# Attention on one core: single-bank maxima, three banks for each kind of scores, and context products for two key tiles in a row

## The chip, the cores and the metric

The kernel runs on one core of a Trainium2 chip. The metric is the device time of one execution in microseconds. A core has TensorE (matrix products, which land in the eight PSUM banks), VectorE, ScalarE, GpSimd and SyncE, each with its own instruction stream; they meet at semaphores. In rows of the profile PE is the product and PEld the load of its weights.

## The reference, cut to what matters

Input x is 8 batches of 512 rows of 128 numbers. A feed-forward part with eight experts (two chosen per row) stands before and after an attention part; only the attention part is touched here.

```python
x = x + 0.5 * ffn(layernorm(x))
y = layernorm(x)                       # 8 x 512 x 128
Q, K, V = heads(y @ Wq + bq), heads(y @ Wk + bk), heads(y @ Wv + bv)   # 16 heads of 8
scores = einsum('bhqd,bhkd->bhqk', Q, K) * scale
attn = softmax(scores, axis=-1)        # over 512 keys
ctx = einsum('bhqk,bhkd->bhqd', attn, V)
x = x + ctx @ Wo + bo
x = x + 0.5 * ffn(layernorm(x))
```

## The kernel before

The streams are written by hand: each engine has its function (`pe_attention`, `act_attention`, `dve_attention`, `pool_attention`, `sp_attention`), and waits are explicit. Nothing is scheduled by a tool, so the order in the code is the order on the engine.

Attention runs in rounds t = -2 to 9 of 64 steps (`STEPS` = 4 groups of heads x 4 tiles of 128 rows x 4 heads). Rounds 2 to 5 are two turns of a loop of two rounds; the others are written out (`LOOP`, `steps`). In the tables here round 1 is t = 0, so round 3 is t = 2. In step s of round t:

- `scores_t` (L934) makes the transposed scores of one head, 128 keys by 512 queries, into one of two banks (`ST_BANK`). ScalarE's `prob` (L1026) takes the exponential into `probs`, a ring of eight 128x512 tiles.
- `scores` (L923) makes the untransposed scores of one head, 128 queries by 512 keys, half a round ahead, into one of four banks (`S_BANK`). They serve for the maximum over keys alone: VectorE's `maxima` (L1089) reduces two neighbouring banks at once, 128x1024 to 128x2, after both products. The maxima are split in two parts (`max_parts`, L1098 and L1100), transposed on TensorE (`nmaxT`, L968), copied (L1119) and sent by DMA into rows of the query stack `q_st`, so that the transposed product subtracts them.
- `context` (L946) multiplies four tiles of `probs` with the values, four products in two passes each, into the context bank: eight records in a row, called a context block below. It comes once per four steps, at steps 5, 9, ... and at step 1 for the last of the round before. After four blocks ScalarE's `context_out` (L1031) copies the bank.
- `misc` work is done at the steps that the table `MISC` names, through one bank: transposes of the context (`turn`, L973) at steps 10, 26, 43, 58, the output product `o` (L981) at 18, `v` and `xT` at 28 and 31, q and k at 35 and 46 (L994, then ScalarE L1051 and L1063, then VectorE L1141), logits, count and `rT` of the second expert part at 2, 50 and 62.

Beside this VectorE adds the first expert rows (L759), and does the statistics and norms of both layer norms and the routing of the second expert part. `entry_ahead` says which product of `scores` belongs to a step. A `scores` pair waits until the maxima of the pair two before are done (`s_read`), a `scores_t` until the exponential two before is done (`probs` semaphore). The banks are: 0 and 1 transposed scores, 2 to 5 scores, 6 context, 7 the small products.

Of the kernel before, what the change touches and what calls it, by code (L numbers as in the profile page):

```python
# [27 lines left out]
P = 128  # L28
# [26 lines left out]
def macaron(nc, x_in, Wq, bq, Wk, bk, Wv, bv, Wo, bo, Wg, W1, b1, W2, b2, Ws1, bs1, Ws2, bs2, out):  # L55
# [39 lines left out]
    with ctx:  # L95
# [78 lines left out]
        RING = 8  # L174
        probs = sb("probs", [P, RING, SEQ])
# [696 lines left out]
        ST_BANK, S_BANK, CTX_BANK, MISC_BANK = 0, 2, 6, 7  # L872
# [41 lines left out]

        def pe_attention(pe):
            def scores(b, j):
# [11 lines left out]
            def scores_t(b, s):  # L928
# [4 lines left out]
                wait(pe, at["probs"], STEPS * b + s - 1)  # L933
                pe.matmul(bank[:, ST_BANK + s % 2, :], k_st[:, g, r, kt * P:(kt + 1) * P],  # L934
                          q_st[:, g, :], start=True, stop=True).then_inc(at["st_ps"], 1)

            def context(b, par, q):
# [7 lines left out]
                for r in range(R):  # L945
                    mm = pe.matmul(heads(bank, r, RP)[:, CTX_BANK, :], v_st[:, par, kt, g * R + r, :],  # L946
                                   probs[:, (R * q + r) % RING, :], start=kt == 0, stop=kt == QT - 1)
# [49 lines left out]
            def round_(t, par, half):  # L997
                for s in range(STEPS):
                    if exists(t, BATCH):
                        scores_t(t, s)  # L1000
# [21 lines left out]
        def act_attention(act):  # L1022
            def prob(b, s):
# [41 lines left out]
            def round_(t, par, half):  # L1065
                for s in range(STEPS):
                    if s == 4 and exists(t - 1, BATCH):
                        context_out(t - 1, G - 1)
                    if s % (QT * R) == 4 and s > QT * R and exists(t, BATCH):
                        context_out(t, s // (QT * R) - 1)  # L1070
                    if exists(t, BATCH):
                        prob(t, s)
# [10 lines left out]
        def dve_attention(dve):  # L1083
            def maxima(b, j):

                g, qt, r = j // (QT * R), j // R % QT, j % R
                dve.wait_ge(at["s_ps"], STEPS // 2 * b + j // 2 + 1)
                slot2 = S_BANK + j % 4 - 1
                dve.tensor_reduce(nmax[:, g % 2, r - 1:r + 1, qt], bank[:, slot2:slot2 + 2, :],  # L1089
                                  AX.X, ALU.max, negate=True).then_inc(at["s_read"], 1)  # L1090

            def max_parts(b, g):
# [3 lines left out]
                dve.wait_ge(at["s_read"], 2 * QT * (n + 1))  # L1096
# [47 lines left out]
            def round_(t, par, half):  # L1144
                for s in range(STEPS):
# [26 lines left out]
                    if s % 4 in (0, 3):  # L1172
                        j = s - 1 if s % 4 == 0 else s - 2
                        ahead, of = entry_ahead(t, j)
                        if exists(ahead, BATCH):
                            maxima(ahead, of)
                            if of % (QT * R) == QT * R - 1:
                                max_parts(ahead, of // (QT * R))
# [22 lines left out]
        def sp_attention(sp):  # L1201
            def stack(b, par, g):
# [10 lines left out]
                elif g >= 2:  # L1213
                    sp.wait_ge(at["s_ps"], QT * R // 2 * (g - 2) + 1)
# [193 lines left out]
```

## Time and profile before

| | us |
|---|---|
| median of 3 runs (1119.91 to 1120.9) | 1120.41 |
| profiled execution | 1123.19 |
| its span | 1121.4 |
| attention stage, first to last transposed-scores product | 364.8 to 858.1 |
| TensorE busy in the span | 959.7 |
| VectorE busy | 850.1 |
| ScalarE busy | 706.3 |

The profile is one execution. Busy time is the union of an engine's records; records of neighbouring instructions can overlap, so that a full engine's starts stand closer than its durations say. Idle time before an instruction is put down to what released it. The eight rounds of the stage take 61.5, 62.0, 62.1, 63.3, 70.3, 62.8, 57.1 and 54.2 us; the first three and the sixth are alike, the fifth holds the loop's turn, the last two have less work.

### The profile page before, as it was taken

Reading aid. Unit: us, or ns where it says so; the run is one execution under the profiler, and the core shown is the slowest. Engines: PE = TensorE matmul, PEld = TensorE weight load, DVE = VectorE, ACT = ScalarE, POOL = GpSimd, SP = SyncE. Lnnn points to the kernel's source line nnn. Section 1 sums busy time; section 2 is a strip of 40 time slices with the busy share of each in tenths; the row PEclk is TensorE's granted clock in tenths of the full one; section 3 lists DMA queues with packets and bytes.
Section 4 is the critical chain, followed back from the end, with each engine's and each line's share of the span. In section 5 each row is a group of like instructions: output and inputs, shape, how many; then the busy total and the mean of one; then the engine's idle time right before and its main releaser. Section 6 shows DMA issues by size and latency. Waiting matters only on the chain. (4 is left out here: it accounts for less than half of the span.)

```text
span 1121.4 us, 19017 instructions
## 1 busy us (share of the span) xinstructions
PE 959.7 (86%) x4864; PEld 622.4 (55%) x4864; DVE 850.1 (76%) x1941; ACT 706.3 (63%) x1232; POOL 440.6 (39%) x443
## 2 busy tenths in 40 slices
PE   2789599999327899999999899999997579999986
PEld 2667377777213444455454545555543467777764
DVE  5867589999236778788787778878872569999868
ACT  0456478888211566666666566667665368888884
POOL 2777348888710000101302013130303616888840
PEclk9989789999756999999999899999999689999998
DMA  6113434454123213131413113131100344555325
GB/s 178 49 46 128 119 104 150 151 157 145 45 69 106 80 35 110 35 96 33 129 35 102 46 35 114 32 110 34 54 3 20 112 121 137 152 161 162 105 84 172
DMA packets 86883, 105.33 MB, mean 94 GB/s; under 512 B 14552, under 2 KB 52568, under 8 KB 86808
## 3 DMA queue, kind: packets, MB, share of 16 engines
q1 hardware_dynamic: 76824, 83.90, 25.2%
q0 software_dynamic: 9984, 20.60, 5.4%
q8 instruction: 27, 0.44, 0.2%
q14 instruction: 48, 0.39, 0.1%
HBM read 62.41 MB, written 41.45 MB: 93 GB/s over the span
## 5 line engine op out<-in xcount | busy, mean ns | idle before, releaser
L1026 ACT ACTIVATE sb_probs<-banks 128x512 f32<-128x512 f32 x512 | 289.3, 598 | 166.0 <-PE banks L934 156.4
L1089 DVE TENSOR_REDUCE sb_nmax<-banks 128x2 f32<-128x1024 f32 x256 | 305.5, 1218 | 28.6 <-PE banks L923 23.2
L934 PE MATMUL banks<-sb_xb,sb_xT 128*128 128x512 f32 x512 | 235.4, 462 | 8.3 <-ACT sb_probs L1026 6.9
L795 POOL DMA_INDIRECT expert_rows<-sb_y_rows,sb_result_i x184 | 196.8, 1070 | 50.3 <-issue 49.9
L923 PE MATMUL banks<-sb_xT,sb_xb 128*128 128x512 f32 x512 | 197.8, 426 | 20.5 <-DVE sb_nmax L1089 19.5
L706 DVE TENSOR_TENSOR sb_h_lo<-banks,sb_h_hi 128x512 fp32r<-128x512 f32 x248 | 165.4, 686 | 44.9 <-ACT sb_h_hi L409 44.2
L934 PEld LDWEIGHTS banks<-sb_xb,sb_xT 128*128 128x128 f32 x512 | 97.0, 190 | 154.5 <-ACT sb_probs L1026 137.3
L409 ACT ACTIVATE sb_h_hi<-banks 128x512 fp32r<-128x512 f32 x248 | 148.7, 599 | 13.7 <-PE banks L296 1.8
L470 POOL TENSOR_SCALAR sb_vare<-sb_mv 128x4 f32<-128x4 f32 x24 | 5.6, 232 | 354.6 <-DVE sb_mv L463 354.4
L946 PE MATMUL banks<-sb_probs,sb_v_st 128*32 128x512 f32 x1024 | 137.1, 607 | 6.1 <-ACT sb_ctx_raw L1031 3.9
L403 ACT ACTIVATE banks<-banks,sb_b_col 128x512 f32<-128x512 f32 x184 | 122.5, 666 | 30.7 <-PE banks L296 19.6
L923 PEld LDWEIGHTS banks<-sb_xT,sb_xb 128*128 128x128 f32 x512 | 100.4, 198 | 56.4 <-DVE sb_nmax L1089 35.6
L772 POOL DMA_INDIRECT sorted_rows<-sb_y_rows,sb_row_i x64 | 62.4, 976 | 97.6 <-DVE sb_row_i L541 80.4
L294 PE MATMUL banks<-sb_xb,sb_w_hi 128*128 128x512 f32 x184 | 85.7, 466 | 11.0 <-DVE sb_w_lo L690 5.5
L786 POOL TENSOR_TENSOR sb_w_lo<-sb_w_raw,sb_w_hi 128x512 fp32r<-128x512 f32 x46 | 59.8, 1300 | 57.8 <-DVE sb_w_hi L696 57.1
L295 PE MATMUL banks<-sb_xb,sb_w_hi 128*128 128x512 f32 x184 | 74.5, 405 | 0.0
L296 PE MATMUL banks<-sb_xb,sb_w_lo 128*128 128x512 f32 x184 | 74.1, 403 | 0.0
L772 POOL DMA_INDIRECT sorted_rows<-sb_xn,sb_row_i x64 | 62.8, 982 | 27.8 <-issue 17.9
L294 PE MATMUL banks<-sb_h_hi,sb_w_hi 128*128 128x512 f32 x184 | 73.2, 398 | 0.1
L296 PE MATMUL banks<-sb_h_hi,sb_w_lo 128*128 128x512 f32 x184 | 73.0, 397 | 0.0
L295 PE MATMUL banks<-sb_h_lo,sb_w_hi 128*128 128x512 f32 x184 | 72.3, 393 | 0.0
L403 ACT ACTIVATE banks<-banks,sb_bs_col 128x512 f32<-128x512 f32 x64 | 42.4, 662 | 25.4 <-PE banks L296 24.6
(169 smaller groups left out, 1536.9 us busy)
## 6 DMA issues: line engine op xcount, KB each, us to landing
sb_w_raw<-in_L_ffn_W_dram SPq DMA_DIRECT2D x92, 256.0 KB
sb_x_rows<-sorted_rows SPq DMA_DIRECT2D x46, 260.0 KB
sb_picked<-expert_rows SPq DMA_DIRECT2D x16, 512.0 KB, 4.7
sb_xb<-q_stacks SPq DMA_DIRECT2D x32, 192.0 KB
sb_xT<-k_stacks SPq DMA_DIRECT2D x128, 48.0 KB
sorted_rows<-sb_no_tokens SPq DMA_DIRECT2D x16, 260.0 KB, 2.5
q_stacks<-sb_qk_hi SPq DMA_DIRECT2D x14, 256.0 KB
k_stacks<-sb_qk_hi SPq DMA_DIRECT2D x14, 256.0 KB
```

Source lines behind the costliest of these rows:

```text
L294: pe.matmul(o, wh, xh, start=first, stop=False)
L295: pe.matmul(o, wh, xl, start=False, stop=False)
L296: return pe.matmul(o, wl, xh, start=False, stop=last)
L403: act.activation(bank[:, H_BANK + c, :], bank[:, H_BANK + c, :], ACT.Relu, bias=bias)\
L409: act.activation(h_hi[:, c, :], bank[:, H_BANK + c, :], ACT.Copy).then_inc(s["h_hi"], 1)
L706: dve.tensor_tensor(h_lo[:, c, :], bank[:, H_BANK + c, :], h_hi[:, c, :].bitcast(F32), ALU.subtract)\
L795: pool.indirect_dma_start(ys, bass.IndirectOffsetOnAxis(ap=result_i[:, par, j:j + 1], axis=0), y_rows[:, par, j, 0:D], None).then_inc(s["s ...
L923: mm = pe.matmul(bank[:, S_BANK + j % 4, :], q_st[:, g, qt * P:(qt + 1) * P], k_st[:, g, r, :], start=True, stop=True)
L934: pe.matmul(bank[:, ST_BANK + s % 2, :], k_st[:, g, r, kt * P:(kt + 1) * P], q_st[:, g, :], start=True, stop=True).then_inc(at["st_ps"], 1)
L946: mm = pe.matmul(heads(bank, r, RP)[:, CTX_BANK, :], v_st[:, par, kt, g * R + r, :], probs[:, (R * q + r) % RING, :], start=kt == 0, stop= ...
L1026: act.activation(probs[:, s % RING, :], bank[:, ST_BANK + s % 2, :], ACT.Exp).then_inc(at["probs"], 1)
L1089: dve.tensor_reduce(nmax[:, g % 2, r - 1:r + 1, qt], bank[:, slot2:slot2 + 2, :], AX.X, ALU.max, negate=True).then_inc(at["s_read"], 1)
```

## The change

- `maxima` reduces one bank per instruction, 128x512 to 128x1, one in each step. `s_ps` and `s_read` count singles.
- Banks 0 to 2 hold transposed scores, 3 to 5 scores; a product goes to bank (step + parity of the round) mod 3 (`third`). `scores_t` waits for the exponential three before, `scores` for the maximum three before (`freed`).
- `scores` runs in the same step as its `scores_t`, one per step, where it came none, one or two per step.
- `context` runs twice in a row once per eight steps, at steps 10, 18, ... and at step 2 for the last two of the round before.
- The ring has 16 tiles: ten in `probs` and two each in `w1_raw`, `w2_raw` and `yT`, which the expert parts use before and after. `context_out` comes one step earlier.

```diff
-        RING = 8
-        probs = sb("probs", [P, RING, SEQ])
+        RING = 16
+        probs = sb("probs", [P, 10, SEQ])
...
-        ST_BANK, S_BANK, CTX_BANK, MISC_BANK = 0, 2, 6, 7
+        ST_BANK, S_BANK, CTX_BANK, MISC_BANK = 0, 3, 6, 7
...
+        def ring(s):
+            i = s % RING
+            return probs[:, i, :] if i < 10 else (w1_raw, w2_raw, yT)[(i - 10) // 2][:, i % 2, :]
+        def third(par, j):
+            return (j + par) % 3
+        def freed(par, b, j):
+            return STEPS * b + j - (1 if par == 0 and j < 2 else 2)
...
-                if j % 2 == 0:
-                    wait(pe, at["s_read"], STEPS // 2 * b + j // 2 - 1)
-                mm = pe.matmul(bank[:, S_BANK + j % 4, :], q_st[:, g, qt * P:(qt + 1) * P], k_st[:, g, r, :],
-                               start=True, stop=True)
-                if j % 2:
-                    mm.then_inc(at["s_ps"], 1)
+                wait(pe, at["s_read"], freed(par, b, j))
+                pe.matmul(bank[:, S_BANK + third(par, j), :], q_st[:, g, qt * P:(qt + 1) * P], k_st[:, g, r, :],
+                          start=True, stop=True).then_inc(at["s_ps"], 1)
...
-                wait(pe, at["probs"], STEPS * b + s - 1)
-                pe.matmul(bank[:, ST_BANK + s % 2, :], k_st[:, g, r, kt * P:(kt + 1) * P],
+                wait(pe, at["probs"], freed(par, b, s))
+                pe.matmul(bank[:, ST_BANK + third(par, s), :], k_st[:, g, r, kt * P:(kt + 1) * P],
...
-                    for j in {0: (s - 1,), 1: (), 2: (s - 2,), 3: (s - 2, s - 1)}[s % 4]:
-                        ahead, of = entry_ahead(t, j)
-                        if exists(ahead, BATCH):
-                            scores(ahead, of)
-                    if s == 1 and exists(t - 1, BATCH):
-                        context(t - 1, 1 - par, G * QT - 1)
-                    if s % R == 1 and s > R and exists(t, BATCH):
-                        context(t, par, s // R - 1)
+                    ahead, of = entry_ahead(t, s)
+                    if exists(ahead, BATCH):
+                        scores(ahead, par if s + 2 * QT * R < STEPS else 1 - par, of)
+                    if s % (2 * R) == 2:
+
+                        b, q, of_par = (t, s // R, par) if s > 2 else (t - 1, G * QT, 1 - par)
+                        if exists(b, BATCH):
+                            context(b, of_par, q - 2)
+                            context(b, of_par, q - 1)
...
-                wait(act, at["pv_ps"], G * QT * b + s // R - 1)
-                act.activation(probs[:, s % RING, :], bank[:, ST_BANK + s % 2, :], ACT.Exp).then_inc(at["probs"], 1)
+                wait(act, at["pv_ps"], G * QT * b + (s - RING) // R + 1)
+                act.activation(ring(s), bank[:, ST_BANK + third(par, s), :], ACT.Exp).then_inc(at["probs"], 1)
...
-                dve.wait_ge(at["s_ps"], STEPS // 2 * b + j // 2 + 1)
-                slot2 = S_BANK + j % 4 - 1
-                dve.tensor_reduce(nmax[:, g % 2, r - 1:r + 1, qt], bank[:, slot2:slot2 + 2, :],
+                dve.wait_ge(at["s_ps"], STEPS * b + j + 1)
+                dve.tensor_reduce(nmax[:, g % 2, r:r + 1, qt], bank[:, S_BANK + third(par, j):S_BANK + third(par, j) + 1, :],
                                   AX.X, ALU.max, negate=True).then_inc(at["s_read"], 1)
...
-                    if s % 4 in (0, 3):
-                        j = s - 1 if s % 4 == 0 else s - 2
-                        ahead, of = entry_ahead(t, j)
-                        if exists(ahead, BATCH):
-                            maxima(ahead, of)
+                    ahead, of = entry_ahead(t, s)
+                    if exists(ahead, BATCH):
+                        maxima(ahead, par if s + 2 * QT * R < STEPS else 1 - par, of)
```

The change adds lines, so L934 becomes L944, L923 L935, L946 L956, L968 L978, L973 L983, L1089 L1097.

TensorE, end of round t = 1, steps 55 to 58, up to the transpose of the context (sb_xb and sb_xT are the query and key stacks, L934 the transposed scores, L923 the scores, L946 the context). Before:

```order
L934 MATMUL banks<-sb_xb,sb_xT 128x512 [waits probs_att]
L923 MATMUL banks<-sb_xT,sb_xb 128x512
L923 MATMUL banks<-sb_xT,sb_xb 128x512 [waits s_read_att]
L934 MATMUL banks<-sb_xb,sb_xT 128x512 [waits probs_att]
L923 MATMUL banks<-sb_xT,sb_xb 128x512
L934 MATMUL banks<-sb_xb,sb_xT 128x512 [waits probs_att]
L946 MATMUL banks<-sb_probs,sb_v_st 32x512 [waits probs_att]
L946 MATMUL banks<-sb_probs,sb_v_st 32x512 x3
L934 MATMUL banks<-sb_xb,sb_xT 128x512 [waits probs_att]
L923 MATMUL banks<-sb_xT,sb_xb 128x512 [waits s_read_att]
L973 MATMUL banks<-sb_ident,sb_ctx_raw 128x128 [waits ctx_raw_att,nmaxT_att]
L973 MATMUL banks<-sb_ident,sb_ctx_raw 128x128 x3
```

And in the changed kernel, steps 56 to 58:

```order
L944 MATMUL banks<-sb_xb,sb_xT 128x512 [waits probs_att]
L935 MATMUL banks<-sb_xT,sb_xb 128x512 [waits s_read_att]
L944 MATMUL banks<-sb_xb,sb_xT 128x512 [waits probs_att]
L935 MATMUL banks<-sb_xT,sb_xb 128x512 [waits s_read_att]
L944 MATMUL banks<-sb_xb,sb_xT 128x512 [waits probs_att]
L935 MATMUL banks<-sb_xT,sb_xb 128x512 [waits s_read_att]
L956 MATMUL banks<-sb_probs,sb_v_st 32x512 [waits ctx_raw_att,probs_att]
L956 MATMUL banks<-sb_probs,sb_v_st 32x512 x3
L956 MATMUL banks<-sb_probs,sb_v_st 32x512 [waits probs_att]
L956 MATMUL banks<-sb_probs,sb_v_st 32x512 x3
L983 MATMUL banks<-sb_ident,sb_ctx_raw 128x128 [waits ctx_raw_att,nmaxT_att]
L983 MATMUL banks<-sb_ident,sb_ctx_raw 128x128 x3
```

The single context block at step 57 is gone from there; two stand together at step 58, with the transpose of the context behind them, and every scores product has a wait of its own.

VectorE, the loop's first round (t = 2 and 4), from the statistics of the layer norm at step 21 to the division of the context at step 26 (L1119 is the copy of the transposed maxima, L478 a norm, L1126 and L1128 the division). Before:

```order
L463 BN_AGGR sb_mv<-sb_bn 128x2 [waits stats_att,xn_att]
L463 BN_AGGR sb_mv<-sb_bn 128x2 x3
L1119 CAST sb_nmaxT<-banks 32x128 [waits nmax_in_1,nmaxT_ps_att]
L1087 REGISTER_ALU
L1089 TENSOR_REDUCE sb_nmax<-banks 128x2 [waits s_ps_att]
L1087 REGISTER_ALU
L1089 TENSOR_REDUCE sb_nmax<-banks 128x2 [waits s_ps_att]
L478 TENSOR_SCALAR sb_x_rows<-sb_X,sb_mv,sb_rstd 128x128 [waits rstd_att]
L1126 RECIPROCAL sb_rden<-banks 128x16 [waits ctxT_ps_att,turn_ps_att]
L1128 TENSOR_TENSOR sb_ctx_n<-banks,sb_rden 128x4x32 [waits rden_att]
```

And in the changed kernel, from the copy of the maxima at step 22 on:

```order
L1127 CAST sb_nmaxT<-banks 32x128 [waits nmax_in_1,nmaxT_ps_att]
L1096 REGISTER_ALU
L1097 TENSOR_REDUCE sb_nmax<-banks 128x1 [waits s_ps_att]
L1096 REGISTER_ALU
L1097 TENSOR_REDUCE sb_nmax<-banks 128x1 [waits s_ps_att]
L1096 REGISTER_ALU
L1097 TENSOR_REDUCE sb_nmax<-banks 128x1 [waits s_ps_att]
L479 TENSOR_SCALAR sb_x_rows<-sb_X,sb_mv,sb_rstd 128x128 [waits rstd_att]
L1096 REGISTER_ALU
L1097 TENSOR_REDUCE sb_nmax<-banks 128x1 [waits s_ps_att]
L1134 RECIPROCAL sb_rden<-banks 128x16 [waits ctxT_ps_att,turn_ps_att]
L1136 TENSOR_TENSOR sb_ctx_n<-banks,sb_rden 128x4x32 [waits rden_att]
```

Between the copy and the division there were two reductions of two banks; there are four of one bank now, the last of them behind the norm of step 26.

## Rows read from the trace of the kernel before

**Rows 1.** The page: its span, and busy time of each engine with its share.

```profile
span 1121.4 us, 19017 instructions
...
PE 959.7 (86%) x4864; PEld 622.4 (55%) x4864; DVE 850.1 (76%) x1941; ACT 706.3 (63%) x1232; POOL 440.6 (39%) x443
```

**Rows 2.** Windows of rounds 3, 5 and 8; bounds, length, busy time (instructions), clock, DMA.

```profile
488.30:550.40 62.10, 60.03 (x335) 31.98 (x334) 52.18 (x112) 41.83 (x77) 7.22 (x9) 1.00 0.23 64
...
613.70:684.00 70.30, 63.39 (x336) 34.58 (x335) 52.61 (x112) 42.08 (x78) 12.29 (x15) 0.93 0.22 65
...
803.90:858.10 54.20, 51.61 (x286) 24.59 (x285) 30.95 (x73) 37.46 (x70) 12.69 (x15) 1.00 0.08 24
```

**Rows 3.** Groups of VectorE in round 3: count, busy, mean ns, idle before.

```profile
L1089 DVE TENSOR_REDUCE sb_nmax<-banks 128x2 f32<-128x1024 f32 x32 | 38.3, 1217 | 1.6 <-PE banks L923 1.5
L759 DVE SCALAR_TENSOR_TENSOR sb_X<-sb_picked,sb_gate,sb_X 128x128 f32 x8 | 2.7, 343 | 1.0 <-DMA sb_picked<-expert_rows 1.0
...
L1141 DVE TENSOR_TENSOR sb_qk_lo<-banks,sb_qk_hi 128x512 fp32r<-128x512 f32 x2 | 1.4, 692 | 4.3 <-ACT sb_qk_hi L1063 4.3
...
L538 DVE TENSOR_REDUCE sb_row_f<-sb_hot 128x64 f32 x1 | 0.2, 211 | 0.0
```

**Rows 4.** Waits of round 3: sum in us, times, longest.

```profile
ACT sb_probs L1026 <- PE banks L934: 18.1, 30, 1.3
...
PEld banks L923 <- DVE sb_nmax L1089: 3.7, 7, 1.0
```

**Rows 5.** Timeline, TensorE, steps 57 and 58: start, us, engine, line, count.

```profile
544.20 1.06 PE L946 MATMUL banks<-sb_probs,sb_v_st 128*32 128x512 f32 x8
545.20 0.50 PE L934 MATMUL banks<-sb_xb,sb_xT 128*128 128x512 f32 x1
545.53 0.40 PE L923 MATMUL banks<-sb_xT,sb_xb 128*128 128x512 f32 x1
545.77 0.60 PE L973 MATMUL banks<-sb_ident,sb_ctx_raw 128*128 128x128 f32 x4
```

**Rows 6.** Timeline, VectorE, the same stretch.

```profile
543.35 2.36 DVE L1089 TENSOR_REDUCE sb_nmax<-banks 128x2 f32<-128x1024 f32 x2
...
546.41 0.26 DVE L1126 RECIPROCAL sb_rden<-banks 128x16 f32<-128x16 f32 x1 [0.62 <-PE banks L973]
```

**Rows 7.** Timeline, the product for q and the work that follows it.

```profile
522.18 1.02 PE L994 MATMUL banks<-sb_xnT,sb_wq 128*128 128x512 f32 x2
...
523.24 0.66 ACT L1051 ACTIVATE banks<-banks,sb_bqs_col 128x512 f32<-128x512 f32 x1 [0.70 <-PE banks L994]
...
524.78 0.61 ACT L1063 ACTIVATE sb_qk_hi<-banks 128x512 fp32r<-128x512 f32 x1
...
525.42 0.69 DVE L1141 TENSOR_TENSOR sb_qk_lo<-banks,sb_qk_hi 128x512 fp32r<-128x512 f32 x1 [2.04 <-ACT sb_qk_hi L1063]
```

**Rows 8.** Timeline, a scores product that waits for a maximum.

```profile
537.22 1.22 DVE L1089 TENSOR_REDUCE sb_nmax<-banks 128x2 f32<-128x1024 f32 x1
...
538.49 0.50 PE L923 MATMUL banks<-sb_xT,sb_xb 128*128 128x512 f32 x1 [0.68 <-DVE sb_nmax L1089]
```

**Rows 9.** Timeline, a maximum that waits for its second product.

```profile
581.55 0.63 PE L923 MATMUL banks<-sb_xT,sb_xb 128*128 128x512 f32 x2
...
581.98 1.23 DVE L1089 TENSOR_REDUCE sb_nmax<-banks 128x2 f32<-128x1024 f32 x1 [0.79 <-PE banks L923]
```

**Rows 10.** Timeline, TensorE, two context blocks of the last half round.

```profile
837.28 1.06 PE L946 MATMUL banks<-sb_probs,sb_v_st 128*32 128x512 f32 x8
...
840.38 1.06 PE L946 MATMUL banks<-sb_probs,sb_v_st 128*32 128x512 f32 x8
```

**Rows 11.** Timeline, TensorE, first logits product of round 3 and what follows the last.

```profile
490.90 0.17 PE L235 MATMUL banks<-sb_wg_hi,sb_w_hi 128*128 128x8 f32 x1
...
492.15 0.48 PE L934 MATMUL banks<-sb_xb,sb_xT 128*128 128x512 f32 x1
```

**Rows 12.** Timeline, TensorE, the output product of round 3.

```profile
506.26 1.05 PE L981 MATMUL banks<-sb_wo,sb_ctxT 128*128 128x128 f32 x8
```

More of the change, by code:

```diff
@@ L913, in heads, with scores @@
             return ap[RP * r:RP * r + rows]
+        def ring(s):
[5 more added lines that the diff above has]
+            return STEPS * b + j - (1 if par == 0 and j < 2 else 2)
         def pe_attention(pe):
-            def scores(b, j):
+            def scores(b, par, j):
                 g, qt, r = j // (QT * R), j // R % QT, j % R
@@ L946, in context @@
                     mm = pe.matmul(heads(bank, r, RP)[:, CTX_BANK, :], v_st[:, par, kt, g * R + r, :],
-                                   probs[:, (R * q + r) % RING, :], start=kt == 0, stop=kt == QT - 1)
+                                   ring(R * q + r), start=kt == 0, stop=kt == QT - 1)
                 mm.then_inc(at["pv_ps"], 1)
@@ L1066, in round_ @@
                 for s in range(STEPS):
-                    if s == 4 and exists(t - 1, BATCH):
+                    if s == 3 and exists(t - 1, BATCH):
                         context_out(t - 1, G - 1)
-                    if s % (QT * R) == 4 and s > QT * R and exists(t, BATCH):
+                    if s % (QT * R) == 3 and s > QT * R and exists(t, BATCH):
                         context_out(t, s // (QT * R) - 1)
                     if exists(t, BATCH):
-                        prob(t, s)
+                        prob(t, par, s)
                     if s in MISC and MISC[s][0] in ("ctxT", "v", "xT", "q", "k", "rT") and present(t, *MISC[s]):
@@ L1083, in dve_attention, with maxima @@
         def dve_attention(dve):
-            def maxima(b, j):
+            def maxima(b, par, j):
                 g, qt, r = j // (QT * R), j // R % QT, j % R
-                dve.wait_ge(at["s_ps"], STEPS // 2 * b + j // 2 + 1)
-                slot2 = S_BANK + j % 4 - 1
-                dve.tensor_reduce(nmax[:, g % 2, r - 1:r + 1, qt], bank[:, slot2:slot2 + 2, :],
+                dve.wait_ge(at["s_ps"], STEPS * b + j + 1)
+                dve.tensor_reduce(nmax[:, g % 2, r:r + 1, qt], bank[:, S_BANK + third(par, j):S_BANK + third(par, j) + 1, :],
                                   AX.X, ALU.max, negate=True).then_inc(at["s_read"], 1)
@@ L1171, in round_ @@
                             dve_place(dve, rt[1], t - 2, None, PLACE_AT.index(s) + 1)
-                    if s % 4 in (0, 3):
-                        j = s - 1 if s % 4 == 0 else s - 2
-                        ahead, of = entry_ahead(t, j)
-                        if exists(ahead, BATCH):
-                            maxima(ahead, of)
-                            if of % (QT * R) == QT * R - 1:
-                                max_parts(ahead, of // (QT * R))
+                    ahead, of = entry_ahead(t, s)
+                    if exists(ahead, BATCH):
+                        maxima(ahead, par if s + 2 * QT * R < STEPS else 1 - par, of)
+                        if of % (QT * R) == QT * R - 1:
+                            max_parts(ahead, of // (QT * R))
                     if s in MISC and MISC[s][0] not in ("ctxT", "v", "xT") and present(t, *MISC[s]):
@@ L1213, in stack @@
                 elif g >= 2:
-                    sp.wait_ge(at["s_ps"], QT * R // 2 * (g - 2) + 1)
+                    sp.wait_ge(at["s_ps"], QT * R * (g - 2) + 1)
                 sp.dma_start(q_st[0:MAX_ROW, g, :].bitcast(F32),
```

8 lines of the change are left out of this document (4 added, 4 removed).

## The prediction

> **What bounds the kernel now.** The page's share of the span comes first: TensorE is busy 86% of it and VectorE 76% [rows 1], too close together to name one. So I turned to the attention stage, the only one that the diff touches, and read it by rounds (one round is one batch's 64 steps; windows cut at the first transposed-scores product of each). An ordinary round takes 62.1 us, with TensorE busy 60.0, VectorE 52.2 and ScalarE 41.8 [rows 2]. TensorE's figure is no load: its records overlap, and a 0.40 us product is followed by the next after 0.23 us. What it must do per round by start-to-start distances is 128 score products at 0.23 (29.4), 16 context blocks at 1.00 (16) and some 7 us of small products, 52 to 54 us. VectorE's 52.2 is nearly its real need, since its records overlap by little. Neither engine is full; the wait view says how they hold each other up: ScalarE waits 18.1 us of the round for transposed scores, TensorE's weight loads wait 3.7 us for maxima [rows 4], and VectorE waits 4.3 us in two places for the high part of q and k [rows 3]. The round is a chain of short handovers, so what counts is how far each engine may run ahead, which is the number of banks.
>
> **Part 1: single maxima instead of pairs.** One reduction of two banks takes 1.217 us, one of 64 columns 0.211 [rows 3]; the line through both gives 0.68 for one bank. Two in a row take 2.36 against 1.22 for one [rows 6], so the next starts 0.08 us before the record ends: 1.13 per pair now, 0.60 per single then. That is 0.065 us more per pair, 2.1 us per round, and VectorE needs 54.3. Bounds: 0.58 (half of 1.13 with nothing added; a gain is excluded below 0.565) to 0.68 (no overlap). I take 0.60, since the same overlap shows between unlike instructions.
> The Trainium skill (VectorE: DVE Perf Modes, "The DRAIN you can't avoid") says that the next VectorE instruction does not start until the pipe has emptied, and its rules ask to keep the count of instructions low. By that each reduction would cost its whole record; the rows show an overlap of 0.08 us, so the trace agrees only in part.
>
> **Part 2: three banks for scores.** Before, four banks in pairs; now three, each freed by its own maximum. After a maximum's record ends, the waiting product starts 0.05 us later (537.22 + 1.22 to 538.49) [rows 8], and a reduction starts 0.43 after the start of its product (581.55 + 0.23 to 581.98) [rows 9]. A product may start 0.68 + 0.05 = 0.73 us after the third maximum before it began. While VectorE works through singles at 0.60 plus what stands between, TensorE, which could give one step per 0.46, is held to VectorE's rate.
>
> **Part 3: two context blocks together.** One takes 1.00 us from its start to the next product (544.20 to 545.20), and the product after that comes 0.33 later instead of 0.23 [rows 5], because its weights were not loaded ahead. Two in a row: between 1.80 (both weight changes hidden) and 2.00; I take 1.90. In that time nothing new reaches VectorE or ScalarE. From the last scores product before the pause to the first maximum after it: 0.33 + 1.90 + 0.34 + 0.43 = 3.0 us. The three banks hold at most three maxima, 1.8 us of work.
>
> **The sum for a group of eight steps.** Maximum 1 starts at 0, maximum 5 at 4 x 0.60 = 2.4, and the eighth scores product 0.74 after that; then the 3.0. Together 6.14 us, against two groups of four of some 3.1 now: the last half round, where the maxima are gone, still shows 837.28 to 840.38, 3.10 [rows 10]. Eight groups make 49.1. Saved on the context side is only one exposed weight load per eight steps, and VectorE's pace eats it.
> To this comes what lies between. VectorE's other 80 instructions take 52.2 - 38.3 = 13.9 us of a round [rows 2, 3]. Those between maxima 6 and 8 and in the pause are covered by it; if the pause were gone they would cost their whole time. By the code, some 3.8 us of the rest stand between maximum 1 and 5 of a group and delay the eighth scores product: +3.8. Small products behind a pair of context blocks (steps 2, 10, 18, 26, 50, 58) lengthen the pause, since nothing can pass them: the logits 1.25 (490.90 to 492.15), the output product until its sum is done and the next maximum can start, 1.3 (a record of 1.05, 0.23 until its reader, 0.8 for the sum and the next statistics, less the 0.8 of waiting for scores), three transposes 0.6, 0.6 and 0.35 (0.64 from the transpose to its reader) [rows 5, 6, 11, 12]: +4.1. The v and x products make one group TensorE's own: +0.8. At steps 35 and 46 VectorE waits for the high part of q and k: 3.24 us from product to VectorE (522.18 to 525.42) [rows 7], of which the copy of the context (0.48) now goes earlier. VectorE stands 2.2 us late with three banks full: +2.6 for q, +3.3 for k with its neighbours and the count product. Sum: 49.1 + 3.8 + 4.1 + 0.8 + 2.6 + 3.3 = **63.7 us against 62.1**, +1.6 a round.
>
> **What gives and what takes, over the stage.** Six rounds have all this work: +10 us. The seventh lacks x, q, k and the adding of expert rows; there I get the same time as now. In the last half round no maxima run. Then a third bank for the exponentials counts: eight of them at 0.48 with the pause make 5.3 us per eight steps, where now 6.2 pass [rows 10]; with the first half's missing work I take -4. The lead-in before the first round is paced by maxima alone and stays within 1 us. The copies into the borrowed tiles (w1_raw, w2_raw, yT), the ring of 16 and the copy of the context one step earlier cost nothing: no load or other engine touches these tiles in the stage, and each exponential finds its slot read a pause ago. The stacks' loads wait for the same steps as before. The 5.7 us hole at the loop's turn (that round takes 70.3 at a clock of 0.93) [rows 2] stays. Sum: +10 - 4 = +6. The profiled execution took 1123.2 us, so 1129; it lies 2.8 above the median of the runs, so **1126 us**.
>
> **Rivals.**
> *The banks give what they promise.* If VectorE's other work finds its place in the pauses after all, and q and k no longer stall because TensorE is ahead, the 3.8 goes and the two stalls shrink to 2: 58 us a round, -4 on six rounds, with -3 and -6 in the last two and half of that again in doubt: about 1090. For it speaks that ScalarE's 18.1 us of waiting is the largest [rows 4] and a third bank relieves it; against it, that VectorE then needs 54.3 of 58 with pauses of 3.0 us which three banks cannot bridge.
> *An even exchange.* The stalls of q and k now sit after shorter queues, and the gains and losses above cancel: 1120.
> *Slower, reductions one by one.* If a reduction that waits on its own semaphore starts only when the one before has ended, each of the four that set the pace in a group costs 0.68: 4 x 0.085 x 8 = 2.7 us a round more, 20 in all: 1146. It decides from about 0.63 per single on. Speaks for it: 64 waits in place of 32 per round. Against: the 2.36 for two reductions, each of which has its own wait too [rows 6].
> *The clock.* TensorE's granted clock was 1.00 in ordinary rounds and 0.93 in the one with the hole [rows 2], so 1.2 GHz follows long idleness there; new holes are under 1.5 us. Were a tenth of the stage at the low level, about 40 us of products would take twice their time: some 1160.
> The Trainium skill (TensorE: Matmul & The Clock Gate, "A second HAM failure mode: psum-queue depth-cycling") warns that products which cycle through PSUM banks with small idle gaps can make the clock swing. The ordinary rounds wait on banks all the time and stay at 1.00, so the trace speaks against it here.
> That the change does not do what it says is out: the built order has single waits and pairs of context blocks at each place.
>
> **How the numbers follow.** Forecast 0.42 (1118 to 1136), banks pay 0.26 (1080 to 1118), even 0.15, one by one 0.13, clock 0.04. 0.2% is 2.2 us, about what a measurement can tell: faster 0.29, same 0.17, slower 0.54. The range takes in half of the second case and the reductions' upper bound: 1098 to 1148.
>
> **What the changed profile would show.** Single maxima of 0.68 us, 0.60 apart; VectorE's busy time in a round up by about 2 us; the scores product waiting for maxima far more than 3.7 us, ScalarE idle before exponentials in fewer and longer pieces; two context blocks in 1.9 us; an ordinary round near 63.7. I am wrong if the scores product hardly waits (then banks pay), or if VectorE's other work mostly falls in the pauses.

## The result, and the profile after

| | before | after |
|---|---|---|
| median, us (runs beside each other) | 1120.66 (1119.91 to 1123.61) | 1142.61 (1136.62 to 1143.74) |
| ratio, 95% interval | | 1.0174 (1.0147 to 1.0201) |
| span of the profiled execution, us | 1121.4 | 1140.9 |
| from the span's start to the first transposed-scores product | 364.8 | 362.3 |
| the stage's eight rounds | 493.3 | 514.1 |
| the rest | 263.3 | 264.5 |

The change makes the kernel 1.7% slower, some 22 us. The span grew by 19.5 us, and the attention stage by 20.8. The rounds in turn, cut at the first transposed-scores product of each: 61.5, 61.9, 62.2, 63.3, 70.3, 62.8, 57.1, 54.2 before, and 63.5, 66.9, 66.7, 67.4, 70.7, 69.5, 58.0, 51.5 after. The first six take 22.7 us more in all, the last takes 2.7 less.

The page of the changed kernel, as in [rows 1]:

```profile
span 1140.9 us, 19343 instructions
...
PE 962.0 (84%) x4864; PEld 629.2 (55%) x4864; DVE 866.9 (76%) x2197; ACT 697.0 (61%) x1232; POOL 439.7 (39%) x443
```

256 more VectorE instructions and 16.8 us more of its time. The windows of rounds 3, 5 and 8, columns as in [rows 2]:

```profile
492.60:559.30 66.70, 61.68 (x335) 33.63 (x334) 54.25 (x145) 41.16 (x77) 7.49 (x9) 0.97 0.21 60
626.80:697.50 70.70, 61.95 (x336) 33.88 (x336) 54.17 (x145) 40.93 (x77) 12.25 (x15) 0.95 0.23 65
825.00:876.40 51.40, 49.92 (x284) 24.78 (x283) 30.04 (x89) 35.32 (x69) 10.81 (x13) 1.00 0.08 23
```

An ordinary round (the third) takes 4.6 us more though VectorE's busy time rose by only 2.1, and TensorE's granted clock in it is 0.97. VectorE's groups in that round, against [rows 3]:

```profile
L1097 DVE TENSOR_REDUCE sb_nmax<-banks 128x1 f32<-128x512 f32 x65 | 42.4, 677 | 1.9 <-PE banks L935 1.7
L760 DVE SCALAR_TENSOR_TENSOR sb_X<-sb_picked,sb_gate,sb_X 128x128 f32 x8 | 2.7, 340 | 3.4 <-DMA sb_picked<-expert_rows 3.1 <-issue 0.3
...
L1149 DVE TENSOR_TENSOR sb_qk_lo<-banks,sb_qk_hi 128x512 fp32r<-128x512 f32 x2 | 1.4, 692 | 2.8 <-ACT sb_qk_hi L1072 2.8
```

And its waits, against [rows 4]:

```profile
PEld banks L935 <- DVE sb_nmax L1097: 13.4, 24, 1.9
ACT sb_w_raw L1035 <- PE banks L944: 10.4, 5, 2.8
ACT sb_ctx_raw L1040 <- PE banks L956: 7.5, 4, 2.6
...
ACT sb_probs L1035 <- PE banks L944: 5.4, 11, 1.1
PE banks L935 <- DVE sb_nmax L1097: 4.3, 6, 1.6
...
DVE sb_X L760 <- DMA sb_picked<-expert_rows: 3.1, 1, 3.1
DVE sb_qk_lo L1149 <- ACT sb_qk_hi L1072: 2.8, 2, 1.9
```

Two things stand here. The weight loads of the scores product wait 13.4 us for maxima in 24 pieces, where it was 3.7 in 7 before (the 4.3 us of the products lie within the same waits: a load of 535.60 that waited 1.62 us and its product of 535.61 that waited 1.31), and ScalarE waits 15.8 us for transposed scores in 16 pieces of up to 2.8, where it was 18.1 in 30 of up to 1.3 (another 7.5 us in 4 pieces it waits for the context blocks, ahead of the copy that comes one step earlier): that is the exchange that the prediction described. But there is also a wait that it did not price: the first adding of expert rows waits 3.1 us for its load, before 1.0 [rows 3].

The two context blocks, TensorE, steps 55 to 58 (the place of [rows 5]):

```profile
537.78 0.49 PE L935 MATMUL banks<-sb_xT,sb_xb 128*128 128x512 f32 x1
538.21 1.92 PE L956 MATMUL banks<-sb_probs,sb_v_st 128*32 128x512 f32 x16
540.06 0.50 PE L944 MATMUL banks<-sb_xb,sb_xT 128*128 128x512 f32 x1
540.40 0.39 PE L935 MATMUL banks<-sb_xT,sb_xb 128*128 128x512 f32 x1
```

VectorE around the product for q and around that pair (against [rows 6, 7]):

```profile
531.71 0.69 DVE L1097 TENSOR_REDUCE sb_nmax<-banks 128x1 f32<-128x512 f32 x1 [0.66 <-PE banks L935]
534.26 0.69 DVE L1149 TENSOR_TENSOR sb_qk_lo<-banks,sb_qk_hi 128x512 fp32r<-128x512 f32 x1 [1.86 <-ACT sb_qk_hi L1072]
...
535.67 1.27 DVE L1097 TENSOR_REDUCE sb_nmax<-banks 128x1 f32<-128x512 f32 x2
...
538.73 1.24 DVE L1097 TENSOR_REDUCE sb_nmax<-banks 128x1 f32<-128x512 f32 x2
540.83 0.69 DVE L1097 TENSOR_REDUCE sb_nmax<-banks 128x1 f32<-128x512 f32 x1 [0.85 <-PE banks L935]
```

The pair takes 538.21 to 540.06, 1.85 us; from the last scores product before it to the first maximum behind it 537.78 to 540.83, 3.05 us (forecast 3.0). Two maxima in a row take 1.27 (forecast 0.60 + 0.68 = 1.28).

The paragraph of the Trainium skill of which the prediction took the first half (VectorE: DVE Perf Modes, "The DRAIN you can't avoid") goes on: "A next op that is not held starts earlier". The trace agrees: 1.27 for two records of 0.677.

### The profile page after: what moved, and what is told of

It is laid out like the page before. It is cut to its first block and busy times, and to the rows that moved or that the text cites. A ratio compares the mean times of both kernels' runs of the same rounds, so it can differ in the third digit from the quotient of the medians.

```text
span 1140.9 us, 19343 instructions
## 1 busy us (share of the span) xinstructions
PE 962.0 (84%) x4864; PEld 629.2 (55%) x4864; DVE 866.9 (76%) x2197; ACT 697.0 (61%) x1232; POOL 439.7 (39%) x443
## 5 line engine op out<-in xcount | busy, mean ns | idle before, releaser
L1097 DVE TENSOR_REDUCE sb_nmax<-banks 128x1 f32<-128x512 f32 x512 | 329.5, 677 | 28.8 <-PE banks L935 21.0
L935 PE MATMUL banks<-sb_xT,sb_xb 128*128 128x512 f32 x512 | 230.6, 459 | 49.3 <-DVE sb_nmax L1097 45.5
L944 PE MATMUL banks<-sb_xb,sb_xT 128*128 128x512 f32 x512 | 225.3, 443 | 1.8 <-ACT sb_yT L1035 0.7
L1035 ACT ACTIVATE sb_probs<-banks 128x512 f32<-128x512 f32 x320 | 174.4, 610 | 61.5 <-PE banks L944 56.3
L935 PEld LDWEIGHTS banks<-sb_xT,sb_xb 128*128 128x128 f32 x512 | 102.1, 200 | 133.1 <-DVE sb_nmax L1097 116.6
L944 PEld LDWEIGHTS banks<-sb_xb,sb_xT 128*128 128x128 f32 x512 | 99.7, 195 | 48.8 <-issue 20.3
L1035 ACT ACTIVATE sb_w_raw<-banks 128x512 f32<-128x512 f32 x128 | 71.7, 598 | 81.8 <-PE banks L944 81.7
L956 PE MATMUL banks<-sb_probs,sb_v_st 128*32 128x512 f32 x640 | 95.7, 601 | 0.0
```

Source lines behind the costliest of these rows:

```text
L935: pe.matmul(bank[:, S_BANK + third(par, j), :], q_st[:, g, qt * P:(qt + 1) * P], k_st[:, g, r, :], start=True, stop=True).then_inc(at["s_p ...
L944: pe.matmul(bank[:, ST_BANK + third(par, s), :], k_st[:, g, r, kt * P:(kt + 1) * P], q_st[:, g, :], start=True, stop=True).then_inc(at["st ...
L1035: act.activation(ring(s), bank[:, ST_BANK + third(par, s), :], ACT.Exp).then_inc(at["probs"], 1)
L1097: dve.tensor_reduce(nmax[:, g % 2, r:r + 1, qt], bank[:, S_BANK + third(par, j):S_BANK + third(par, j) + 1, :], AX.X, ALU.max, negate=True ...
```

## The experiments

Two questions were put to the chip: which half of the change costs (the single maxima with three banks, or the pair of context blocks), and what the late load of the expert rows has in it. P is the theory that the pause of the paired blocks costs, L that the load does, W that it is VectorE's work: two reductions in place of one, each with its own wait. Ratios are against the kernel before, run on the same chip. Each median is good to some 0.3%, or 3 us, so that a difference of two kernels that were both changed is known to some 4 us. An early load of the expert rows is called "early load" from here on.

### 1. The changed kernel with one context block every four steps

```
- if s % (2 * R) == 2:
-     ... context(b, of_par, q - 2)
-     context(b, of_par, q - 1)
+ if s % R == 2:
+     ... context(b, of_par, q - 1)
```

> The changed kernel with one context block every four steps again (steps 2, 6, 10, ...), all else as changed. Theory P (pause): the slow part is the pause of 1.95 us in which no scores product is issued, which three banks of 0.60 us maxima cannot bridge; with a pause of 1.0 us they can, a group of four steps is then set by VectorE's own work (4 x 0.60 + 0.9 of other work = 3.3 us), a round comes to 58 to 61 us, and the kernel to 1095 to 1115 us, below the kernel before. Theory W (work): the loss is the 256 added reductions and their waits, wherever the context products stand; then 1135 to 1145 us, as the changed kernel.

Measured: 1128.91 us, 1.0076 (1.0045 to 1.0107). The pairing costs 13.7 of the 22 us; this lies between the two expectations. Its waits for the expert rows were still 5.61, 2.71, 1.43, 3.35 and 3.49 us in rounds 1 to 4 and 6, so the rest was not yet explained.

### 2. The kernel before with single maxima

```
- dve.tensor_reduce(nmax[:, g % 2, r - 1:r + 1, qt], bank[:, slot2:slot2 + 2, :], ...)
+ for i in range(2):
+     slot, head = S_BANK + j % 4 - 1 + i, r - 1 + i
+     dve.tensor_reduce(nmax[:, g % 2, head:head + 1, qt], bank[:, slot:slot + 1, :], ...)
```

> The kernel before with each reduction of two banks split in two of one bank, issued back to back after the same pair of products; banks, order and context blocks as before. Theory P: VectorE's work grows by 2.1 us in a round of which it is idle 10 us; about half shows, 1123 to 1131 us. Theory W: nearly the whole loss of 22 us is here, 1135 to 1145 us.

Measured: 1121.8 us, 1.0013 (0.9987 to 1.0038): nothing that can be told from none, and less than either expectation. The groups of VectorE from 420 to 850 us show why; first of this kernel, then of the kernel before:

```profile
L1090 DVE TENSOR_REDUCE sb_nmax<-banks 128x1 f32<-128x512 f32 x426 | 267.7, 681 | 16.7 <-PE banks L923 11.7 <-issue 3.9
```

```profile
L1089 DVE TENSOR_REDUCE sb_nmax<-banks 128x2 f32<-128x1024 f32 x214 | 255.5, 1217 | 20.6 <-PE banks L923 15.6 <-issue 4.3
```

12.2 us more of busy time, and 3.9 less of waiting for products before it; the rest came out of other idle time of VectorE. Splitting the reductions costs some 1 us by itself. Here the second of the two has no wait of its own; W with its waits is out by experiment 6, where every maximum waits for itself and the kernel is no slower than the kernel before with the same load.

### 3. The kernel before with pairs of context blocks and the ring of 16

```
- if s == 1 and exists(t - 1, BATCH): context(t - 1, 1 - par, G * QT - 1)
- if s % R == 1 and s > R and exists(t, BATCH): context(t, par, s // R - 1)
+ if s % (2 * R) == 1:
+     ... context(b, of_par, q - 2)
+     context(b, of_par, q - 1)
```

> The kernel before with two context blocks in a row once per eight steps (steps 1, 9, ...), the ring of 16 tiles, and all else as before: two banks for transposed scores, four for scores, reductions of two banks. Theory P: both sides suffer from the pause; with two banks the exponentials go at 0.62 us per step after it, so that eight steps take about 7.1 us instead of 6.3, some +6 us a round: 1155 to 1170 us. Theory W: nothing but a saved weight load, 1115 to 1122 us.

Measured: 1145.15 us, 1.0203 (1.0152 to 1.0254): 24.6 us slower, all of the change's loss and a little more, but less than the 34 to 49 that P had expected. It waits for the expert rows as the kernel before does (3.48, 2.15, 2.17 and 2.17 us in rounds 1, 2, 4 and 6), so this is the pause (with the ring of 16 that comes with it). Its round 3 takes 65.1, and its round 8 takes 58.9 where the changed kernel's takes 51.4:

```profile
492.90:558.00 65.10, 60.22 (x336) 32.75 (x336) 52.41 (x112) 41.98 (x78) 7.40 (x9) 1.00 0.21 62
823.60:882.50 58.90, 54.97 (x287) 25.82 (x285) 30.66 (x73) 37.86 (x70) 12.99 (x15) 0.94 0.07 22
```

Round 8 has few maxima; with two banks for exponentials the pair costs 4.7 us there against the kernel before, with three banks it gains 2.7. A part of the 4.7 is the clock, 0.94 here and 1.00 in the kernel before: at 1.00, in experiment 7, round 8 took 56.1, so 1.9 us more.

### 4 and 5. The load of the expert rows issued early

```
- if exists(t + 2, BATCH) and ...: sp_pick(sp, 0, t + 2, par)      (at the round's start)
+ if g == G - 1 and exists(t + 3, BATCH) and ...: sp_pick(sp, 0, t + 3, 1 - par)
      (ahead of the sending of the last group's maxima)
- steps(sp, FIRST_ROUND, ROUNDS, LOOP[0], LOOP[1], round_)
+ steps(sp, FIRST_ROUND, ROUNDS, 2, 4, round_)
```

SyncE's queue in the changed kernel; the load stands behind the maxima and the six parts of q and k:

```profile
486.53 0.69 SPq L1234 DMA_DIRECT2D sb_xb<-sb_nmaxT  x1
487.33 1.22 SPq L1245 DMA_DIRECT2D q_stacks<-sb_qk_hi  x2
...
491.63 0.59 SPq L864 DMA_DIRECT2D sb_picked<-expert_rows  x1
```

and in the changed kernel with the early load, ahead of them:

```profile
471.63 0.38 SPq L864 DMA_DIRECT2D sb_picked<-expert_rows  x1
477.31 0.69 SPq L1234 DMA_DIRECT2D sb_xb<-sb_nmaxT  x1
```

On the changed kernel:

> The changed kernel with SyncE's load of the expert rows (sb_picked) for the next round issued before the send of the maxima of step 54 and the six loads of q and k parts, instead of behind them; SyncE's loop covers two rounds and not four. Theory P with the load as its second cause: in the changed kernel VectorE waits 3.1 us at step 1 of an ordinary round for this load (1.0 before), and TensorE's clock falls right after; with the wait gone 2 to 3 us per round in five rounds, 1128 to 1134 us. Rival: the wait covers one of the maxima that would come next, and nothing is gained, 1140 to 1145 us.

Measured: 1121.69 us, 1.0001 (0.9978 to 1.0025). It gains 20.9 us, more than both expectations. On the kernel before:

> The kernel before with the load of the expert rows issued early, as in e_pick and with nothing else changed. In the kernel before VectorE waits 10.7 us in all for this load (3.5 in the first round, 1.0 to 2.2 in most others). Theory P+L (the change costs by its pauses, and by the load that now comes too late): the early load is worth about its wait here too, 1108 to 1113 us, so that the changed kernel without the load's wait (1121.7) is still 9 to 13 us slower. Rival L (the load alone): the wait was free here since other work covered it, 1118 to 1122, and the whole loss of the change was the load.

Measured: 1108.55 us, 0.9887 (0.986 to 0.9914). It gains 12.8 there. Two things follow. The late load costs both kernels, and the changed one 8.1 us more. And with the load out of the way the change still costs 1121.69 - 1108.55 = 13.1 us: that is its own price. The two kernels ran on different chips; by the ratios it is 6.7 and 12.8, the first known to some 5 us and the second to some 4.

In all rounds the kernel before waits 10.6 us for this load and the changed one 22.0. That the kernel before gains more than its waits has its reason at the loop's turn, where engines stand with nothing to wait for: 6.6 us of the gain lie in round 5, where the granted clock also rises from 0.93 to 1.00. Idle time put down to "issue", from 500 to 800 us, in the kernel before:

```profile
ACT sb_probs L1026 <- issue: 5.7, 1, 5.7
DVE sb_nmax L1089 <- issue: 4.3, 3, 4.0
```

and in the kernel before with the early load, where no such row of ScalarE is left:

```profile
DVE sb_nmax L1089 <- issue: 2.6, 3, 2.3
```

The window in which the kernel before stands at that turn:

```profile
616.00:620.00 4.00, 0.00 (x0) 0.00 (x0) 0.34 (x1) 0.00 (x0) 2.74 (x3) 0.79 0.78 254
```

TensorE, VectorE and ScalarE stand nearly still and the DMA engines are busy for 0.78 of the time. With the early load round 5 takes 63.7 us in place of 70.3. The same in the four kernels that ran with both places of the load, late and early:

| | VectorE's hole, us | round 5, us |
|---|---|---|
| before | 4.0, 2.3 | 70.3, 63.7 |
| changed | 7.2, 3.8 | 70.7, 68.8 |
| changed, one context block (1 and 6) | 6.4, 4.0 | 70.8, 66.4 |
| before, pair of blocks (3 and 7) | 3.7, 2.3 | 73.9, 67.8 |

So one large load at the wrong moment cost a wait and a longer hole. The hole does not go away with it, and ScalarE's does not always shrink. The kernel with one context block and the early load still has

```profile
ACT sb_probs L1034 <- issue: 4.9, 1, 4.9
```

where it was 4.8 with the late load. That the hole is instructions that come in late behind the load's data is argued from the coincidence; the trace does not show which fetch was late.

### 6 and 7. One block or a pair, with the early load

One context block on the changed kernel (the edits of 1 and 4):

> Three banks for each kind of scores and single maxima as changed, but one context block every four steps, and the early load. Theory P+L: e_one_context had 20.6 us of waits for the load in its trace and took 1128.9; most of these go, 1108 to 1114 us. Rival: as e_pick, 1121, if the pause matters no more once the load is early.

Measured: 1106.2 us, 0.9853 (0.9822 to 0.9884), somewhat more gain than expected (the waits for the load that went were 16.6 us in the stage, and not 20.6). The pair on the kernel before (the edits of 3 and 4):

> e_two_contexts (the kernel before with two context blocks in a row, two banks for transposed scores, four for scores, paired maxima) with the early load. Its trace had 10.4 us of waits for it. Theory P+L: 1133 to 1138 us, so that two blocks in a row cost some 25 us on the kernel before, load or no load, while the third bank for transposed scores takes a part of that back in the changed kernel. Rival L: 1118 to 1124, the pairs cost nothing once the load is early.

Measured: 1130.93 us, 1.0093 (1.0057 to 1.0129), near P+L and clear of rival L. The four kernels with the early load make a square:

| | one block every 4 steps | pair every 8 |
|---|---|---|
| four banks, maxima of pairs | 1108.6 | 1130.9 |
| three banks, single maxima | 1106.2 | 1121.7 |

"Banks" here is the whole of the other half of the change: three banks each, single maxima, one scores product in each step; these were not taken apart further. They gain 2.4 us with single blocks, which can't be told from nothing, and 9.2 with pairs; the pair costs 22.4 with the old banks and 15.5 with the new ones. The three banks pay back less than half of what the pair takes. The wait for maxima of the scores product's weight loads over 430 to 800 us, changed kernel with the early load:

```profile
PEld banks L935 <- DVE sb_nmax L1097: 70.6, 133, 1.9
```

and the same with one block at a time:

```profile
PEld banks L935 <- DVE sb_nmax L1096: 32.4, 60, 1.9
```

### 8. Maxima over half the columns

On the kernel of experiment 4, with reductions over the first 256 columns; the other half is left out.

```
- bank[:, S_BANK + third(par, j):S_BANK + third(par, j) + 1, :]
+ bank[:, S_BANK + third(par, j):S_BANK + third(par, j) + 1, 0:BLK // 2]
```

> The changed kernel with the early load and each maximum over the first 256 columns alone (the maximum of the other half is left out; the reduction then takes about 0.41 us and starts 0.33 after the one before). Theory P: the scores products wait for VectorE, so a group of eight steps comes down to TensorE's own pace: 7 x 0.46 + 3.0 - 0.43 = 5.8 us, a round to 56 to 58 us, and the kernel to 1055 to 1075 us. Rival (the handover between transposed scores and exponentials, or the small products, set the pace): less than 15 us of gain, 1107 to 1121.

Measured: 1069.66 us, 0.9539 (0.9496 to 0.9583), as P expected, though its third round takes 59.2 us and not 56 to 58. Round 3 and the reductions in it:

```profile
462.90:522.10 59.20, 56.60 (x335) 33.51 (x335) 38.76 (x144) 39.90 (x77) 7.79 (x9) 1.00 0.23 68
```

```profile
L1097 DVE TENSOR_REDUCE sb_nmax<-banks 128x1 f32<-128x256 f32 x64 | 25.7, 414 | 4.8 <-PE banks L935 4.2
```

VectorE's busy time falls by 15.7 us in the round and the round by 5.9 (65.1 to 59.2). Of the 52 us gained, some 9 lie ahead of the first transposed-scores product. VectorE's pace between pauses does set the round, but more than half of what is taken from it turns into idle time.

### 9, 10 and 12. The low parts of q and k two steps later

VectorE's subtraction that makes the low part of q and k stood right behind the product; here it stands two steps later, with two maxima ahead of it.

```
- if s in MISC and MISC[s][0] not in ("ctxT", "v", "xT") and present(...): misc(t, par, half, s)
+ if s in MISC and MISC[s][0] not in ("ctxT", "v", "xT", "q", "k") and present(...): ...
+ if s - 2 in MISC and MISC[s - 2][0] in ("q", "k") and present(...): misc(t, par, half, s - 2)
```

On the changed kernel with the early load:

> The changed kernel with the early load and with VectorE's low parts of q and k (which wait for ScalarE) taken two steps later, at steps 37 and 48. By theory P VectorE's order of work is what holds TensorE: it waits there 2.8 us per round for ScalarE while the three banks fill, and the groups of steps 35 and 43 are 2.9 and 3.3 us longer than a plain one. With two more maxima ahead of the wait most of it goes: 2 to 2.5 us per round in six rounds, 1106 to 1111 us against 1121.7. Rival: TensorE's small products need the shared bank that the low parts free, so the wait only moves there: 1117 to 1123.

Measured: 1102.06 us, 0.9822 (0.9799 to 0.9844), 19.6 less than without the edit and more than the 11 to 16 expected. With one block at a time besides:

> The same later low parts on the best version so far (three banks each, single maxima, one context block every four steps, early load, 1106.2 us). VectorE waits there for the high parts some 19.8 us in five rounds. Theory P: 1088 to 1097 us. Rival (the shared bank): 1102 to 1108.

Measured: 1087.4 us, 0.9695 (0.9673 to 0.9717), 18.8 less, and 3% faster than the kernel before. On the kernel before with the early load:

> The kernel before with the early load and the later low parts of q and k: whether the change's banks and single maxima give anything once both waits are gone. VectorE waits there for the high parts 21.3 us in five rounds. Theory P: the waits shrink here too, but TensorE then waits for exponentials on two banks, 1092 to 1100 us, so that three banks with single maxima and single context blocks (1087.4) stay ahead by 0.5 to 1%. Rival: 1084 to 1089, the banks give nothing.

Measured: 1100.08 us, 0.9819 (0.9797 to 0.9841), 8.5 less. In round 3 of the fastest of these:

```profile
L1096 DVE TENSOR_REDUCE sb_nmax<-banks 128x1 f32<-128x512 f32 x64 | 42.1, 680 | 2.3 <-PE banks L935 2.1
...
L1148 DVE TENSOR_TENSOR sb_qk_lo<-banks,sb_qk_hi 128x512 fp32r<-128x512 f32 x2 | 1.4, 681 | 0.0
```

```profile
470.90:530.80 59.90, 58.70 (x335) 32.16 (x335) 54.48 (x144) 40.48 (x77) 7.77 (x9) 1.00 0.22 66
```

The wait for the high part is gone (2.8 us before the edit), and the round takes 59.9 with VectorE busy 54.5 of it. On this footing the single maxima with three banks are worth 12.7 us (1100.1 to 1087.4), where they were worth 2.4 with the stall in place. The last two rounds, where q and k are not made, gain 5.5 us in this comparison and 5.3 in the other, so the difference lies in the first six.

### 11. The control: SyncE's loop of two rounds alone

The early load also shortened SyncE's loop from four rounds to two. That edit alone, on the changed kernel:

> The changed kernel with SyncE's loop over two rounds instead of four and the load of the expert rows in its old place: the second difference of e_pick alone. If the early place of the load is what e_pick gained, 1139 to 1145 us. Rival: SyncE's shorter loop leaves less code to fetch at the loop's turn and gives the gain or half of it, 1120 to 1132 us.

Measured: 1140.19 us, 1.0161 (1.0131 to 1.019), 2.4 less than the changed kernel, about what a measurement can tell, as expected if the early place is what counts; its waits for the expert rows were 2.8 to 5.1 us as before. The gain of experiment 4 is the load's.

## Why the prediction was right and where it was not

The direction was right (slower, at 0.54), and so was the reason for it: three banks do not bridge the pause of two context blocks. The size was not: +6 us was forecast over the stage, +20.8 measured, and 1142.6 lies outside the 1118 to 1136 of the forecast's own case. That it lies within the stated range is luck: the range reached up to 1148 for the rival of reductions one by one, which the trace excludes, and 8.1 of the 22 us come from a load that the sum left out. By its steps:

- **Single maxima.** 0.68 long and 0.60 apart, VectorE busy 2.1 more a round: 0.677, two in 1.27, and 54.25 against 52.18 [rows 2]. Right, and since each of the two in 1.27 has its own wait, "reductions one by one" is out.
- **The pair of context blocks.** 1.90 forecast, 1.85 to the next product, 3.0 forecast for the whole pause, 3.05 measured. Right.
- **The even exchange and "the banks give what they promise".** Out: the square shows the banks' gain as 9.2 against 22.4.
- **The ordinary round.** 63.7 forecast, 66.7 measured in the third; with the early load 65.1. So 1.4 us a round is missing in the sum of its groups. From the first maximum of a group to that of the next, the eight groups of that round (steps 3, 11, ... 59) take 8.22, 8.77, 7.50, 6.89, 9.13, 9.39, 7.05 and 8.15 us. Over a plain group of 6.14, q and k take 3.0 and 3.2 (forecast 2.6 and 3.3), and the other six together 9.7 (forecast 3.8 + 4.1 + 0.8 = 8.7). So the terms for what lies between the maxima and for the small products were 1.0 too small, and those for q and k 0.3. Nor are six rounds alike. With the early load in both kernels the eight rounds take 0.6, 1.6, 3.3, 3.4, 5.1, 3.1, 0.7 us more and 2.8 less, where +1.6 six times, 0 and -4 were forecast: the first two have less work, and the fifth has the loop's turn, at a clock of 0.95 against 1.00. Together these profiles have +15.0 for the forecast +6; the medians have 13.1.
- **"The stacks' loads wait for the same steps as before."** This is the step that failed. The sum looked at the stacks' loads and left the load of the expert rows out, though the row of its wait stood in [rows 3] with 1.0 us. In the kernel before the load is issued at 486.45 and first used at 492.75, in the changed one at 491.63 and 498.52. It lies behind the six parts of q and k on SyncE's queue, and the way from the copy of the maxima at step 54 to the point where VectorE would use it, at step 1, became shorter (some 9.3 us against 11.0), since those steps run faster now; from issue to first use it is also 0.6 us more. What the faster steps gained turned into waiting: 22.0 us over the rounds in place of 10.6. Price by experiments 4 and 5: 8.1 us.
- **"The hole at the loop's turn stays."** It did in sum (70.3 and 70.7), but VectorE's part of it grew from 4.0 to 7.2 (the 5.7 is ScalarE's row), and it is not fixed: it shrinks when the load is moved.
- **"New holes are under 1.5 us."** Wrong: VectorE's wait for the expert rows is 3.09 us long in round 3. Windows behind it:

```profile
498.00:500.00 2.00, 1.40 (x7) 0.74 (x6) 1.48 (x4) 1.14 (x2) 0.00 (x0) 1.00 0.04 15
500.00:502.00 2.00, 2.00 (x7) 0.96 (x6) 2.00 (x9) 1.19 (x2) 0.00 (x0) 0.61 0.00 0
502.00:504.00 2.00, 2.00 (x7) 1.53 (x7) 2.00 (x8) 1.12 (x2) 0.00 (x0) 0.54 0.03 8
504.00:506.00 2.00, 2.00 (x16) 0.74 (x18) 2.00 (x12) 1.16 (x3) 0.00 (x0) 1.00 0.03 8
```

TensorE had logits products of 8 columns, three scores products and then a wait for a maximum until 499.52, and its clock was at 1.2 GHz for most of 500 to 504. In the same round with the early load the granted clock was 1.00. The clock rival's price of 1160 was far off, but its mechanism took part. The first six rounds stood at 0.93, 0.97, 0.97, 0.97, 0.95 and 0.95 in the changed kernel, at 0.96, 1.00, 1.00, 1.00, 0.93 and 1.00 before, and with the early load at 0.98, 1.00, 1.00, 1.00, 0.95 and 1.00. So the price of the late load holds slower products too, and not the wait alone.
The Trainium skill (TensorE: Matmul & The Clock Gate, "A second HAM failure mode: psum-queue depth-cycling") warns of a clock that swings when products go round PSUM banks with short pauses. The trace does not bear that out for the bank waits: with the early load the weight loads of the scores product wait 22 times for maxima in round 3 of the changed kernel, 12.7 us in all, at a clock of 1.00. What lowers it is not settled. The wait for the expert rows goes with it in the changed kernel, but the kernel with one context block and the early load, which has no such wait, shows this in round 3, behind a wait of 1.57 us for a maximum, one context block and count products of 8 columns:

```profile
531.40:533.40 2.00, 2.00 (x13) 1.61 (x11) 1.72 (x5) 1.21 (x3) 0.00 (x0) 0.50 0.75 236
```

- **The seventh round and the last half round.** Same time forecast, +0.9 measured; -4 forecast, -2.7 measured. A size each.

The account: 13.1 for the pair less what the banks give, 8.1 for the load, and 0.7 by which the kernel before differs between its measurements (1120.66 and 1121.37), 21.9 in all.

Open: why the later low parts are worth 19.6 us to the changed kernel, whose waits for the high part were the shorter ones (2.8 us a round against 4.3), and 8.5 to the kernel before. That the stall meets three full banks there, with the pause still to come, was not tried by itself. The traces show two things that held the gain of the kernel before down. Its round 5 grew from 63.7 to 66.3 us (clock 1.00 to 0.95), while that of the changed kernel shrank by 2.9. And between 430 and 800 us the weight loads of its count products now wait 5.2 us for the subtraction that frees the shared bank, which is the rival of experiment 9 in a smaller size.

## What to carry to other kernels

Work put together on one engine saves a switch for it and makes a gap for its neighbours, and buffers between them must cover the whole gap: here two blocks of 1.00 us each cost 15 to 22 us over the stage, and the other half of the change, with the third bank, gave back 9 at most. When steps are made faster or shifted, go through every transfer that is issued by one fixed step and used by another, also those that the diff does not touch, and compare the way between with the time to landing. And a stall can hide what a change is worth: the three banks gave 2.4 us while VectorE stood for q and k, and 12.7 when it did not.

## What the runs showed of the hardware that was not expected

- A large load (512 KB) that runs while engines turn a loop goes with a longer hole in their instructions: ScalarE 5.7 and VectorE 4.0 us with the DMA engines busy at 0.78 (254 GB/s) in the kernel before, 2.3 at most in VectorE and no such row of ScalarE with the load issued early (round 5: 70.3 to 63.7). VectorE's hole shrank in all four kernels that had the load in both places; ScalarE's stayed at 4.9 us in the one with single context blocks.
- After a VectorE wait of 3.09 us, around which TensorE ran products of 8 columns and then stood for a maximum, TensorE's granted clock was 0.61 and 0.54 in the next two stretches of 2 us, though TensorE, VectorE and ScalarE were at work again.
- Splitting 214 reductions of 1.22 us into 426 of 0.68 on a VectorE that is 84% busy in the round cost 1.2 us of 1121, which can't be told from nothing.
